# The first pass of a two-layer graph network: the load of the next four windows given out behind the first y store of a four instead of behind the last

## What was changed

Within each four, the load of the four after the next moves from behind the fourth store to behind the first. The last load, of the 106 rows left over, moves in the same way. No instruction is added or taken out, and each load still waits for the same value of `h_made`.

```diff
                             for half in range(2):
                                 for b in range(NB):
                                     store(NB * (2 * i + half) + b, b % 2)
-                                load(2 * i + half + 2, half)
+                                    if b == 0:
+                                        load(2 * i + half + 2, half)
                         for b in range(NB):
                             store(NB * (FOURS - 2) + b, b % 2)
-                        sp.wait_ge(h_made, NB * (FOURS - 1))
-                        sp.dma_start(x_sb[0:LAST, 0, 0, :], x[(WINDOWS - 1) * P:N, :]).then_inc(x_in[0], 16)
+                            if b == 0:
+                                sp.wait_ge(h_made, NB * (FOURS - 1))
+                                sp.dma_start(x_sb[0:LAST, 0, 0, :], x[(WINDOWS - 1) * P:N, :]).then_inc(x_in[0], 16)
```

## What the kernel has to compute

```python
def reference(x, src, dst, ...):                   # x: 6250 x 512, float32; 100000 edges
    h = jnp.maximum(_layernorm(x, axis=-1), 0.0)   # layer norm of each row, relu
    # layer 0
    agg = segment_sum(h[src], dst, N)
    mean_nb = agg / jnp.maximum(deg, 1.0)[:, None]
    h = relu(mean_nb @ W_l.T + b_l + h @ W_r.T)
    x = x + batch_norm(h) * gamma + beta
    # layer 1: layer norm, relu, edge attention, batch norm, added to x
    ...
    return x
```

## Where the time went without the edit

| | |
|---|---|
| time, median of 3 runs | 3742.56 us (3740.06 to 3743.49) |
| the profiled execution's own time | 3740.36 us |
| its span | 3738.0 us |
| busy over the span | PE 81%, DVE 67%, POOL 53%, ACT 44% |
| busy in the stretch from 150 to 200 us, within the pass | PE 38.55 us, ACT 20.71 us, DVE 20.60 us, POOL none |
| granted TensorE clock from 150 to 200 us | 0.90 of full speed |
| first and last statistics of the pass (L632) | 56.5 and 299.0 us |

### Its profile

How to read it: one execution, slowest core, us unless ns; L and a number is a source line. 1 busy time by engine, 2 the same in 40 slices (tenths; PEclk the granted TensorE clock), 3 DMA queues, 4 the chain that set the end, 5 groups by cost and what they waited for, 6 DMA issues and landing times. The chain is left out here.

```text
span 3738.0 us, 59649 instructions
## 1 busy us (share of the span) xinstructions
PE 3025.4 (81%) x11648; PEld 1516.3 (41%) x11649; DVE 2503.8 (67%) x4615; ACT 1632.8 (44%) x6216; POOL 1991.4 (53%) x1929
## 2 busy tenths in 40 slices
PE   4776777777777776599998999999999999999640
PEld 2332222222222222488884444444444444444210
DVE  4444333333333333555557999999999999999999
ACT  2331000000000000222226999999999999999410
POOL 1004777777777776111115555555555555555455
PEclk9887766667776767799998999999999999999865
DMA  2334666666666665344446888887888888888337
GB/s 71 110 109 133 176 176 175 177 175 180 176 175 174 176 175 153 113 143 151 147 145 245 276 277 277 278 275 270 274 276 276 276 276 277 277 276 277 104 116 218
DMA packets 263476, 750.48 MB, mean 201 GB/s; under 512 B 54179, under 2 KB 54181, under 8 KB 263402
## 3 DMA queue, kind: packets, MB, share of 16 engines
q0 software_dynamic: 197504, 615.66, 52.1%
q1 hardware_dynamic: 58910, 121.60, 10.1%
q10 hardware_dynamic: 7020, 12.80, 0.9%
HBM read 750.45 MB, written 77.83 MB: 222 GB/s over the span
## 5 line engine op out<-in xcount | busy, mean ns | idle before, releaser
L1080 POOL DMA_INDIRECT kv<-kv_d,src_t x880 | 876.9, 997 | 633.4 <-PE psw L1226 464.1
L831 POOL DMA_INDIRECT rows<-y_d,src_t x880 | 898.0, 1020 | 555.8 <-DVE rows L838 288.1
L1102 ACT ACTIVATE kv<-kv,wgt 128x64 f32<-128x64 f32 x4400 | 1096.8, 334 | 0.0
L1223 PE MATMUL psa<-kv,hot 128*128 128x512 f32 x1760 | 863.6, 613 | 29.1 <-ACT kv L1102 27.7
L921 PE MATMUL pss<-rows,hot 128*128 128x512 f16 x1760 | 632.5, 494 | 273.4 <-DMA rows<-y_d,src_t 238.0
L1132 DVE TENSOR_TENSOR kv<-kv,ps_q 128x1024 f32<-128x1024 f32 x440 | 533.0, 1211 | 32.6 <-PE ps_q L1207 24.0
L1145 DVE TENSOR_REDUCE score<-kv 128x16 f32<-128x1024 f32 x440 | 531.2, 1207 | 0.0
L1019 ACT ACTIVATE var<-var 128x512 f32<-128x512 f32 x2 | 1.3, 629 | 1187.7 <-DVE var L1006 1187.7
L1223 PEld LDWEIGHTS psa<-kv,hot 128*128 128x128 f32 x1760 | 304.1, 190 | 395.9 <-issue 387.1
L1207 PE MATMUL ps_q<-sums,hotT 128*128 x1760 | 454.4, 381 | 0.1
L855 DVE TENSOR_SCALAR rd<-psc 128x1 f32 (+1 forms) x49 | 7.7, 158 | 599.7 <-PE psc L923 599.7
(11 more groups left out here) (191 smaller groups left out, 3620.1 us busy)
## 6 DMA issues: line engine op xcount, KB each, us to landing
kv_d<-o_sb SPq DMA_DIRECT2D x49, 512.0 KB, 2.8
rows<-y_d,src_t POOLq DMA_INDIRECT x880, 3.7
kv<-kv_d,src_t POOLq DMA_INDIRECT x880, 5.3
y_d<-y SPq DMA_DIRECT2D x49, 256.0 KB, 2.0
x_d<-x_sb SPq DMA_DIRECT2D x49, 256.0 KB, 3.2
h_d<-h SPq DMA_DIRECT2D x49, 256.0 KB, 3.4
h1b<-h_d SPq DMA_DIRECT2D x49, 256.0 KB, 2.7
x1b<-x_d SPq DMA_DIRECT2D x49, 256.0 KB, 4.0
```

The source lines that it names most:

```text
L831: pool.indirect_dma_start(rows[:, u, g, :], None, y_d[0:N, :], bass.IndirectOffsetOnAxis(src_t[:, m:m + 1], 0), bounds_check=limit, oob_is ...
L1080: pool.indirect_dma_start(kv[:, u, g, :], None, kv_d[0:N, :], bass.IndirectOffsetOnAxis(src_t[:, m:m + 1], 0), bounds_check=limit, oob_is_ ...
L1102: last = nc.scalar.mul(v, v, wgt[:, u, g * HEADS + h:g * HEADS + h + 1])
L1223: nc.tensor.matmul(pss[:, ds(par, D)], hot[:, u, g, :].bitcast(F32), kv[:, u, g, D:2 * D], start=False, stop=(g == G - 1), skip_group_chec ...
```

## Expected

VectorE's waits for x were taken to bound the pass, afterwards the chain from statistics to the next rectification. Removing 5.5 us a four, 61 us in all, gave 3742.6 - 61 = 3682 us, range 3670 to 3698.

## Timing with the edit

Faster: a run takes 1.8% less time than it did.

The kernel with the change takes 3673.65 us (median of 4 runs, 3671.1 to 3676.89) against 3741.31 us before (4 runs beside it): a ratio of 0.9822, 95% interval 0.9805 to 0.9839, that is about 67 us gained (60 to 73).

A forecast was written before the change was run, and what follows sets the result against it.

The forecast's parts named there:

- The main cause: In the pass, VectorE waits for x rows once every four windows; all eleven waits, 63.4 us, were expected to go.
- nothing else would hold the load up: At the load's new place, its buffer's windows are rectified at about the time of the first store; no size given.
- the slow matmuls would give nothing of their own: TensorE's twelve matmuls behind the wait: up to 2.5 us more per four could come back, but was left out.
- 1.6 us had been forecast: After the change, the chain from statistics to next rectification leaves TensorE idle about 1.6 us per four.
- The term that was mis-sized: The gain in the pass, taken as the wait for x alone: 5.5 us a four, 61 us in all.
- The way to the other side: Second store queues behind 1 MB; ScalarE waits about 6 us a four; 3745 us, no faster; chances same 0.03, slower 0.01.

## Looking back

### Why the prediction was right

It gave 3682 us with a range of 3670 to 3698; 3673.65 us were measured. The direction and the mechanism hold; the gain, 61 us by the forecast, was 67.7 us. (The forecast counted from 3742.6 us; the runs beside the result gave 3741.31 us for the kernel before.)

**The main cause.** Before, the load of the next four windows of x stood behind the fourth store of y in SP's in-order program, went out only when VectorE was already ready for it, and was waited for eleven times, 63.4 us in all. With the load behind the first store it goes out 10.4 us before it is needed and lands in 5.9 us. No wait for x is left, a four takes 13.8 us in place of 19.6 us, and the next stage starts 62.8 us earlier (254.0 against 316.8 us). That the arrival is what counts is shown by two runs: with the load behind the second store, where it is there 0.5 us before it is asked for, the kernel took 3675.88 us, too close to be told apart; behind the third store, where it is late, VectorE waited 16.8 us for x and the kernel took 3699.16 us. The Trainium skill, "DMA: Bandwidth & Descriptors", section "Rules for kernel authors", says the same: issue a transfer early and wait on its semaphore late. These runs agree, and add that as early as needed is enough.

**That nothing else would hold the load up.** A load may go out only once the rows in its half of the buffer have been rectified. The prediction said that this is so at about the time of the first store. Right: the load followed the store by 0.65 us (169.38 and 170.03).

**That the slow matmuls would give nothing of their own.** Before, TensorE's twelve matmuls behind the wait ran at half its clock in the four that was read (granted 0.50 from 203.9 to 209.3 us, 1.2 of 2.4 GHz; 5.30 us in place of 2.75), and took 4.06 to 5.05 us in most of the others. The prediction left the 2.5 us a four out, because the chain through statistics, deviation, scales and rectification would be the limit in their place. For the load left late that is shown: the turn that follows (TensorE's transposition of the next rectified window) began 5.12 or 5.13 us after their start in nine of ten fours, however long they took. And with TensorE's idle time filled by 18 matmuls the matmuls behind the wait took 2.76 us at full clock, TensorE idled 2.46 us for the rectification right behind, and the kernel took 3746.42 us, not faster than 3741.5 us; the clock fell one window later in six of ten fours instead. The Trainium skill, "TensorE: Matmul & The Clock Gate", section "HAM oscillation — how this bites in real kernels", counts the cold clock behind each DMA wait as lost time on top of the wait. The clock did fall there, as that section says; the loss did not come on top here, since another chain ended at the same moment.

After the change TensorE idles 1.48 us in the four that was read, where 1.6 us had been forecast, and the clock stays full. That matters more than the prediction said. With the load early, the same matmuls begin 4.3 us after the first statistics (166.66 to 170.95) and not 3.4 (200.62 to 203.97), and the turn still follows at 8.5 us. If they took 5.30 us there, they would end 1.1 us too late for it: by this estimate some 12 us of the gain over eleven fours hang on the clock staying up. No run tried that.

**The term that was mis-sized.** The gain was taken as 5.5 us a four, 61 us in all, close to the one wait that was read (5.41 us); the eleven waits on record came to 63.4 us, or 5.8 us each. The loads' distance fell by 5.8 us a four, eleven times 64 us; the pass also started 0.9 us later in the profile after (first store at 86.61 against 85.73 us), which leaves 62.8 us at the start of the next stage. So 2 us of the shortfall are in that term. The other 4.5 us of the gain between the two profiles lie behind the pass, in code that the change does not touch: from the first gather to the end of the span it took 3421.2 us before and 3416.7 us after, and in the runs with the load behind the second and third store and with the idle time filled 3421.7, 3418.8 and 3419.6 us. That stretch scatters by 5 us without regard to where the load stands, so these microseconds are put down to scatter of single profiles. That is not shown: a small gain there would fit the interval of the gain, 60 to 73 us.

**The way to the other side.** It was feared that the store behind 1 MB of load would come late and hold up ScalarE. Stores took 3.5 us at most in place of 2.1 us, and no engine waited for one. With the load behind the second store one took 5.6 us, and ScalarE waited for it once, 1.8 us.

### What to carry to other kernels

In the in-order program of an engine that gives out transfers, a load is only as early as the stores ahead of it, and these wait for the end of the work: place it by two numbers, when its buffer is free and when its data are asked for, and the distance has only to exceed the landing time. Here 7.5 us into a 13.8 us period gave everything and 10.4 us cost about 25 us. Before a slow clock behind a wait is priced, look what else ends at the same moment: here the slow matmuls ended within 0.2 us of another chain and cost nothing, while slow matmuls one window later cost about 1.5 us a four.

### What was not expected of the hardware

With the load behind the third store, TensorE idled twice in half of the fours, and its clock stayed up in one of them and fell in the next after nearly the same idle times: 1.46 and 2.37 us, then matmuls at full clock (2.75 us); 1.27 and 2.37 us, then a mean granted clock of 0.67 over the stretch (4.17 us). The two stretches of this run (us, then busy time and instructions of PE, PEld, DVE, ACT, POOL, then the granted clock, the DMA share and GB/s):

```profile
171.80:175.20 3.40, 3.31 (x19) 1.93 (x20) 1.38 (x2) 1.84 (x5) 0.00 (x0) 1.00 0.26 87
...
187.90:193.00 5.10, 4.97 (x18) 2.47 (x19) 1.38 (x2) 1.86 (x5) 0.00 (x0) 0.67 0.43 132
```

With the idle time of the kernel before filled by matmuls it was the same: behind 2.46 us of idling (once 2.71) the clock stayed full in four of ten fours and fell in six. What decides between the two was not tried. With about 1.5 us of idling a four, after the change, the clock was granted in full from 97 to 247 us.
